# Copying the value sums of three head groups on ScalarE instead of VectorE, and normalising group 2 by DMA and GpSimd

## The chip, the cores and the metric

One Trainium2 chip; the kernel runs as one program on 8 of its cores, each with its own data and without any exchange. The metric is the device time in microseconds of the slowest core. TensorE, VectorE, ScalarE and GpSimd each run their own instructions in program order and wait for one another through semaphores; SyncE here only issues DMAs, also in order.

## The reference, cut to what matters

```python
x = x + attention(layernorm(x))      # batch 2, 2048 tokens, width 256, 16 heads of 16, causal
x = x + moe(layernorm(x))            # 8 routed experts (top 2), 2 shared halves
x = x + gate_block(layernorm(x))
x = x + moe(layernorm(x))
# attention, per head:
att = softmax(where(causal, q @ k.T * hd**-0.5, min))
y = att @ v                          # then all heads side by side, @ W_proj
```

## The kernel before, in words

Each core owns every fourth query of one batch (512 queries) and sees all 2048 keys of that batch. The 16 heads are worked in four groups of four (g = 0 to 3). A group takes 16 steps, one for each block of 128 keys, so the attention loop has 64 steps (k = 0 to 63, NSTEP = 64, KT = 16); at = k % 16 is the step's place in its group. Because of the causal mask a step has fewer query columns the later it stands in its group.

A step goes round the engines: TensorE computes the scores of the four heads (`scores`, L986 or L989, keys by queries), ScalarE takes the exponential (L787 in two halves, L782 in one from at = 8 on), GpSimd clears the masked corner (`affine_select`, L636), and two steps later TensorE multiplies the result with the values (`values`, L1006; in group 3 L1010 and L1013, into two banks). The values carry a column of ones, so row 16 of each head's 32 rows holds the softmax's denominator. Beside this, TensorE and VectorE find the row maxima of the next group (`max_item` L966, `take_max` L1294 and L1297; three PSUM banks in turn), at places written out in `SLOTS`. None of these is left in the last 16 steps. ScalarE and GpSimd split the expert weights into a high and a low part (`piece_high` L690, `split_piece` L574) at the steps in `PREP`; steps 57 to 62 hold such pieces.

When a group's 16 steps are done, its sums stand in the PSUM bank `po`, and the next group's first `values` (two steps into that group) must wait until they are copied to `osb` (semaphore `s_oc`). Then they are normalised:

- groups 0 and 1: VectorE copies (`outputs`, L1316, at = 1 of the next group, in the middle of the step's maxima); SyncE moves the denominators into 128 x 16 with four DMAs (`sums_out`, L498); VectorE takes the reciprocal (L1370, at = 5); SyncE moves them back with four more (`sums_back`, L506); VectorE spreads them over the rows with a shuffle (L1325, at = 8); GpSimd multiplies (L645, at = 10); ScalarE makes the high part `ah` (L797, at = 12); GpSimd the low part `al` (L648, at = 13).
- group 2: VectorE does all of it alone at k = 49: copy, a reciprocal over the full 128 x 512 (L1319), shuffle, multiply (L1331), and after ScalarE's high part at at = 6 the low part (L1336).
- group 3: VectorE does it in two halves of 256 columns, straight from PSUM. The first half starts when step 55 has been multiplied with the values; ScalarE's high part stands after step 59 (`last_high`).

The output projection is added to x as TensorE finds time: `HALF_OUT_AT` puts the first half's product of group 0 at k = 47, of group 1 at k = 48, of group 2 at k = 58 and of group 3 at k = 61. `project_out` waits for `s_al`, the count of low parts. All later work on the first half of the queries (residual, layer norm, routing, the first expert) begins with the product at k = 61.

SyncE's queue at the end of a group g is: wait for the group's last scores, `sums_out(g)`, load one expert (768 KB; two of them, 4 and 5, after group 2), `sums_back(g)`. For group 2 the two sums steps are absent.

Of the kernel before, what the change touches and what calls it, by code (L numbers as in the profile page):

```python
# [13 lines left out]
CH = 512  # L14
# [3 lines left out]
KT = N // P  # L18
# [16 lines left out]
NG = H // HPG  # L35
# [53 lines left out]
NSTEP = NG * KT  # L89
# [35 lines left out]
SLOTS = stream_slots()  # L125
# [15 lines left out]

F_COPY, F_RECIP, F_SPREAD, F_SCALE, F_HIGH, F_LOW = 1, 5, 8, 10, 12, 13

COPY_AFTER = 2


F_HIGH_NEXT = 6
HALF_HIGH_AT = NSTEP - 5
HALF_OUT_AT = {NSTEP - KT - 1: 0, NSTEP - KT: 1, NSTEP - 6: 2, NSTEP - 3: 3}

# [27 lines left out]
def build(nc, xk_in, xq_in, krow_in, live_in, wqkv_in, uqkv_in, sqkv_in, wproj_in, uproj_in, sproj_in,  # L178
# [3 lines left out]
    ACT = mybir.ActivationFunctionType  # L182
# [7 lines left out]
    with ctx:  # L190
# [222 lines left out]
        def _(sp):  # L413
# [79 lines left out]
            def sums_out(g):  # L493
                sp.wait_ge(s_oc, g + 1)
                if g > 0:
                    sp.wait_ge(s_rg, g * HPG * 16)
                for h in range(HPG):
                    sp.dma_start(dsum[32 * h:32 * h + 32, :], osb[32 * h + HD:32 * h + HD + 1, :].rearrange(  # L498
                        "o (s t) -> o s t", s=32)).then_inc(s_dg, 16)

            def sums_back(g):
                sp.wait_ge(s_rd, g + 1)
                if g > 0:
                    sp.wait_ge(s_sh, g)
                for h in range(HPG):
                    sp.dma_start(rden[32 * h:32 * h + 1, :].rearrange("o (s t) -> o s t", s=32),  # L506
                                 dsum[32 * h:32 * h + 32, :]).then_inc(s_rg, 16)
# [14 lines left out]
            for g in range(NG - 1):  # L522

                sp.wait_ge(s_s2, (g + 1) * KT * 2)
                if g == 0:
                    load_queries(NG - 1)
                if g < NG - 2:
                    sums_out(g)
                for e in KEYS_FREE[g]:
                    load_expert(e)  # L530
                if g < NG - 2:
                    sums_back(g)

            sp.wait_ge(s_s2, NSTEP * 2)
            load_expert(6)
# [13 lines left out]
        def _(pool):  # L549
# [81 lines left out]
            for k in range(NSTEP):  # L631
                j = k % KT

                pool.wait_ge(s_ex2, 2 * k + 2)
                block_ = pr[k % PRING][:, :, QB * j:QB * j + QB]
                pool.affine_select(out=block_, in_=block_, compare_op=ALU.is_ge, fill=0.0, base=SEEN,  # L636
                                   pattern=[[0, HPG], [CPB, QB]], channel_multiplier=-1).then_inc(s_msk, 1)
                if k == NSTEP - 2:
                    inverse_std(NSEQ)
                if k in PREP:  # L640
                    split_piece(PREP[k])
                g, at = k // KT - 1, k % KT
                if 0 <= g < NG - 2 and at == F_SCALE:
                    pool.wait_ge(s_sh, g + 1)
                    pool.tensor_tensor(rdb[:, :], osb[:, :], rdb[:, :], ALU.mult).then_inc(s_am, 1)  # L645
                if 0 <= g < NG - 2 and at == F_LOW:
                    pool.wait_ge(s_ah, g + 1)
                    pool.tensor_tensor(al[g][:, :], rdb[:, :], ah[g][:, :].bitcast(f32), ALU.subtract).then_inc(s_al, 1)  # L648

# [22 lines left out]
        def _(act):  # L672
# [83 lines left out]
            def transposed_max(i):  # L756
                g = STREAM[i][0]
                if g > 0:

                    act.wait_ge(s_m[g - 1], 16)  # L760
                act.wait_ge(s_mt, g + 1)
                act.activation(mneg_t[:, :], ring[i % RING][0:HPG * QT, 0:P], ACT.Copy).then_inc(s_mts, 1)
                act.wait_ge(s_mts, g + 1)
                act.dma_start(qp[g % RING][MROW:ROWS, :, :].rearrange("o h (i q) -> o (h i) q", q=P).bitcast(f32),
                              mneg_t[:, :].bitcast(f32)).then_inc(s_m[g], 16)

            def last_high(half):
                cols = slice(half * HALF, (half + 1) * HALF)
                act.wait_ge(s_am, NG + half)
                act.activation(ah[NG - 1][:, cols], rdb[:, cols], ACT.Copy).then_inc(s_ah, 1)  # L770

            transposed_max(STREAM.index((0, "turn")))

            act.wait_ge(s_sig, 16)
            for k in range(NSTEP):
                w0, _ = from_col(k % KT)
                if k >= PRING:
                    act.wait_ge(s_pv, k - PRING + 1)
                if k % KT >= JOINED:
                    act.wait_ge(s_s2, 2 * k + 2)  # L780
                    joined = ps2[k % KT % 2][:, :, :].rearrange("p r (s c) -> p (r s) c", c=MINW)
                    act.activation(pr[k % PRING][:, :, w0:CH], joined[:, :, w0 - CH + MINW:MINW],  # L782
                                   ACT.Exp, scale=exp_scale[:, 0:1]).then_inc(s_ex2, 2)
                else:
                    for r in range(2):
                        act.wait_ge(s_s2, 2 * k + r + 1)
                        act.activation(pr[k % PRING][:, 2 * r:2 * r + 2, w0:CH], ps2[r][:, :, w0:CH],  # L787
                                       ACT.Exp, scale=exp_scale[:, 0:1]).then_inc(s_ex2, 1)
                for i in SLOTS[k]:
                    if STREAM[i][1] == "turn":  # L790
                        transposed_max(i)
                if k in PREP:
                    piece_high(PREP[k])
                g, at = k // KT - 1, k % KT
                if g >= 0 and at == (F_HIGH if g < NG - 2 else F_HIGH_NEXT):
                    act.wait_ge(s_am, g + 1)
                    act.activation(ah[g][:, :], rdb[:, :], ACT.Copy).then_inc(s_ah, 1)  # L797
                if k == HALF_HIGH_AT:
                    last_high(0)
# [400 lines left out]
        def _(dve):  # L1200
# [82 lines left out]
            def take_max(i):  # L1283
                g, b = STREAM[i]
                if b == "turn":
                    if g == NG - 1:
                        group_maxima(g)
                    return
                s, c, h = BANKS[b]
                if b == 0 and g >= 2:  # L1290
                    dve.wait_ge(s_pm, g - 1)
                dve.wait_ge(s_s1, maxes_before(i) + 1)
                if c == s:
                    dve.tensor_tensor_reduce(out=ring[i % RING][:, :], in0=ring[i % RING][:, :], in1=mask_max[:, :], scale=1.0, scalar=-3e38,  # L1294
                                             op0=ALU.add, op1=ALU.max, accum_out=part[g % 2][:, h, s, c:c + 1]).then_inc(s_mx, 1)
                else:
                    dve.tensor_reduce(part[g % 2][:, h, s, c:c + 1], ring[i % RING][:, :], AX.X, ALU.max).then_inc(s_mx, 1)  # L1297
                if b == 0 and g > 0:
                    group_maxima(g - 1)
# [8 lines left out]

            def outputs(g):
                dve.wait_ge(s_pv, (g + 1) * KT)
                if g > 0:

                    dve.wait_ge(s_am, g)
                dve.tensor_copy(osb[:, :], po[:, :]).then_inc(s_oc, 1)  # L1316

            def sums(n, cols, src):
                dve.reciprocal(rden[:, cols], src).then_inc(s_rd, 1)  # L1319

            def spread(n, cols, row):
                if 0 < n < NG - 1:

                    dve.wait_ge(s_al, n)
                dve.stream_shuffle(rdb[:, cols], rden[:, cols], [row] * 32).then_inc(s_sh, 1)  # L1325
# [32 lines left out]
                max_and_norm(i)  # L1358
            for k in range(NSTEP):
                g, at = k // KT - 1, k % KT  # L1360
                for i in SLOTS[k][:COPY_AFTER]:
                    take_max(i)
                if 0 <= g < NG - 2 and at == F_COPY:
                    outputs(g)
                for i in SLOTS[k][COPY_AFTER:]:
                    take_max(i)
                if 0 <= g < NG - 2:
                    if at == F_RECIP:
                        dve.wait_ge(s_dg, (g + 1) * HPG * 16)
                        dve.reciprocal(dsum[:, :], dsum[:, :]).then_inc(s_rd, 1)  # L1370
                    if at == F_SPREAD:
                        dve.wait_ge(s_pconst, 1)
                        dve.wait_ge(s_rg, (g + 1) * HPG * 16)
                        spread(g, slice(0, CH), 0)
                if k == OUT_LOW_AT:
                    dve.wait_ge(s_wph, 1)
                    dve.scalar_tensor_tensor(wpl[:, :, :], wp_raw[:, :, :], scl2[:, 1:2], wph[:, :, :].bitcast(f32),
                                             ALU.mult, ALU.subtract).then_inc(s_wpl, 1)
                if k == NSTEP - KT + F_COPY:

                    outputs(g)
                    dve.wait_ge(s_oc, g + 1)
                    sums(g, slice(0, CH), osb[:, :])
                    scaled(g, slice(0, CH), osb[:, :])
                    low(g, slice(0, CH))


            def half_cols(half):
                return NG - 1 + half, slice(half * HALF, (half + 1) * HALF)
# [246 lines left out]
```

## Time and profile before

| | us |
|---|---|
| median of 3 runs (lowest, highest) | 415.81 (414.87, 418.42) |
| the profiled execution, its own time | 416.16 |
| its span, first to last instruction, core 4 (the slowest) | 414.4 |
| spans of all 8 cores | 408.1 to 414.4 |
| TensorE busy | 383.5 (93%) |
| VectorE / ScalarE / GpSimd busy | 270.1 / 215.7 / 149.8 |

The attention loop runs from about 85 to 209 us on core 4, and the experts from there to the end. About 1.8 us lie outside the span. Start times below are us from the span's start on core 4. An engine's busy share says little here, since every step passes through four engines; what counts is which of them a step waits for last.

### The profile page before, as it was taken

The page shows a single profiled execution, that of the slowest core. Times are in us where ns is not written, and L with a number is a line of the kernel's source. Part 1 is how long each engine was busy: PE and PEld are TensorE (multiplying, and loading weights), DVE is VectorE, ACT ScalarE, POOL GpSimd, SP SyncE. Part 2 cuts the span into 40 slices and gives each one's busy share as a digit, 9 for nine tenths or more (in the row PEclk, how much of TensorE's full clock was granted, in tenths as well). Part 3 has the DMA queues.
Part 4 walks back from the last instruction along what each step waited for, and adds up shares of the span by engine and source line. Part 5 has one row for each costly group of instructions (what it writes and reads, how often), then busy time and mean ns, then how long its engine had stood idle before and what let it go on. Part 6 is the DMA issues. An engine that isn't in the chain of part 4 may idle for free.

```text
span 414.4 us, 7447 instructions; the slowest of 8 cores (408.1 to 414.4 us)
## 1 busy us (share of the span) xinstructions
PE 383.5 (93%) x2774; PEld 309.1 (75%) x2774; DVE 270.1 (65%) x658; ACT 215.7 (52%) x381; POOL 149.8 (36%) x215
## 2 busy tenths in 40 slices
PE   0769899899999999999889799999999999999996
PEld 0558679365455455455479699899999999999995
DVE  2476766988888888732546875486954769554433
ACT  3567510067777777778728353535445363543330
POOL 8273231414423624621647820031332314322231
PEclk9989987579999999989969899999999999999999
DMA  7766558089312002040091000000000000000000
GB/s 201 188 186 218 192 162 164 1 235 203 92 39 78 1 4 79 2 153 2 0 258 66 0 2 2 0 2 0 2 2 0 2 2 0 2 2 25 2 2 25
DMA packets 13927, 26.87 MB, mean 65 GB/s; under 512 B 3227, under 2 KB 7668, under 8 KB 13300
## 3 DMA queue, kind: packets, MB, share of 16 engines
q1 hardware_dynamic: 13282, 26.22, 22.9%
q8 instruction: 22, 0.36, 0.4%
q10 hardware_dynamic: 610, 0.18, 0.3%
q14 instruction: 13, 0.11, 0.1%
HBM read 18.99 MB, written 5.78 MB: 60 GB/s over the span
## 4 chain that ended last, share of the span: by engine, by line
PE 70%; DVE 15%; ACT 5%; DMA 4%; issue 3%; POOL 1%; SPq 1%; DVEq 0%; ACTq 0%
PE bank L966 9%; PE ps L872 8%; PE ps L873 8%; PE ps L874 8%; PE bank L1006 6%; PE bank L872 6%; PE ps L989 5%; PE bank L874 5%; PE bank L873 5%; DMA xs<-xk_in 4%; DVE part L1297 3%; PE ps L986 3%; PE ps L937 1%; DVE bank L1294 1%; PE bank L1152 1%
## 5 line engine op out<-in xcount | busy, mean ns | idle before, releaser
L872 PE MATMUL ps<-xtf,whi 128*128 128x256 f32 x320 | 91.4, 286 | 0.3 <-DVE hf L1533 0.3
L873 PE MATMUL ps<-xtf,whi 128*128 128x256 f32 x320 | 90.8, 284 | 0.0
L874 PE MATMUL ps<-xtf,w_lo 128*128 128x256 f32 x320 | 90.8, 284 | 0.0
L669 POOL TENSOR_TENSOR hh<-hf,hh 128x512 fp32r<-128x512 f32 x30 | 39.4, 1312 | 118.3 <-ACT hh L848 118.3
L966 PE MATMUL bank<-kp,qp 97*128 97x512 f32 x160 | 68.4, 468 | 3.5 <-DVE part L1297 1.8
L1297 DVE TENSOR_REDUCE part<-bank 128x1 f32<-128x512 f32 x96 | 61.4, 685 | 10.8 <-PE bank L966 10.6
L787 ACT ACTIVATE pr<-ps,exp_scale 128x1024 f32<-128x1024 f32 (+7 forms) x64 | 55.9, 924 | 20.6 <-PE ps L989 20.2
L872 PEld LDWEIGHTS ps<-xtf,whi 128*128 128x128 f32 x320 | 61.8, 193 | 0.9 <-DVE hf L1533 0.7
L873 PEld LDWEIGHTS ps<-xtf,whi 128*128 128x128 f32 x320 | 61.7, 193 | 0.0
L874 PEld LDWEIGHTS ps<-xtf,w_lo 128*128 128x128 f32 x320 | 61.6, 193 | 0.0
L1533 DVE SCALAR_TENSOR_TENSOR hf<-ps,b,sil 128x256 f32<-128x256 f32 x80 | 34.9, 478 | 39.2 <-PE ps L874 26.1
L848 ACT ACTIVATE hh<-hf 128x512 fp32r<-128x512 f32 x40 | 25.3, 632 | 65.9 <-DVE hf L1533 65.9
L966 PEld LDWEIGHTS bank<-kp,qp 97*128 97x128 f32 x160 | 31.6, 206 | 26.4 <-DVE part L1297 14.7
L574 POOL TENSOR_TENSOR w_lo<-w_raw,whi 128x256 fp32r<-128x256 f32 x60 | 44.5, 758 | 11.7 <-ACT whi L690 11.5
L1452 DVE SCALAR_TENSOR_TENSOR x<-bank,gate,x 128x256 f32<-128x256 f32 x80 | 34.9, 478 | 20.9 <-PE bank L874 20.8
L636 POOL TENSOR_SCALAR_AFFINE_SELECT pr<-pr 128x128 f32<-128x128 f32 x64 | 20.5, 323 | 76.4 <-ACT pr L787 59.9
L872 PE MATMUL bank<-whi,hh 128*128 128x256 f32 x160 | 47.3, 296 | 0.6 <-DVE x L1452 0.6
L1294 DVE CUSTOM_DVE_ANT_0 bank<-bank,mask_max 128x512 f32<-128x512 f32 x64 | 43.0, 712 | 6.8 <-PE bank L966 6.5
L838 ACT ACTIVATE sil<-ps,b 128x256 f32<-128x256 f32 x80 | 33.3, 467 | 26.4 <-PE ps L874 26.2
L873 PE MATMUL bank<-w_lo,hh 128*128 128x256 f32 x160 | 45.8, 286 | 0.0
L874 PE MATMUL bank<-whi,hh 128*128 128x256 f32 x160 | 45.7, 286 | 0.0
L989 PE MATMUL ps<-qp,kp 98*128 98x512 f32 (+7 forms) x128 | 36.9, 376 | 1.1 <-DMA qp<-mneg_t 0.5
(199 smaller groups left out, 670.3 us busy)
## 6 DMA issues: line engine op xcount, KB each, us to landing
w_raw<-wffn_in SPq DMA_DIRECT2D x10, 768.0 KB, 5.5
kp<-k_split SPq DMA_DIRECT2D x9, 512.0 KB, 10.6
k_split<-kst SPq DMA_DIRECT2D x8, 512.0 KB, 3.6
xs<-xk_in SPq DMA_DIRECT2D x4, 512.0 KB, 11.5
qp<-q_split SPq DMA_DIRECT2D x24, 64.0 KB, 5.1
kp<-kst SPq DMA_DIRECT2D x24, 64.0 KB, 2.1
q_split<-kst SPq DMA_DIRECT2D x2, 512.0 KB, 3.7
wq<-wqkv_in SPq DMA_DIRECT2D x3, 256.0 KB, 9.4
```

The lines of the kernel that those rows point to most:

```text
L574: pool.tensor_tensor(piece_of(wlo, wd_lo, piece), piece_of(wraw, wd_raw, piece), piece_of(whi, wd_hi, piece).bitcast(f32), ALU.subtract).t ...
L669: pool.tensor_tensor(hh[u % HRING][1][:, :, :], hf[u % 2][:, :, :], hh[u % HRING][0][:, :, :].bitcast(f32), ALU.subtract).then_inc(s_hlo, 1)
L787: act.activation(pr[k % PRING][:, 2 * r:2 * r + 2, w0:CH], ps2[r][:, :, w0:CH], ACT.Exp, scale=exp_scale[:, 0:1]).then_inc(s_ex2, 1)
L872: pe.matmul(out_ap, lh, rh, start=start, stop=False)
L873: pe.matmul(out_ap, lh, rl, start=False, stop=False)
L874: return pe.matmul(out_ap, ll, rh, start=False, stop=stop)
L966: pe.matmul(psum[:, :], qp[g % RING][0:MROW, query_place(h), s * P:(s + 1) * P], kp[0:MROW, (HPG * g + h) // 2, c * CH:(c + 1) * CH], star ...
L989: mm = pe.matmul(ps2[r][:, s, c0:CH], keys_, qp[g % RING][0:ROWS, query_place(2 * r + s), c0:CH], start=True, stop=True)
L1294: dve.tensor_tensor_reduce(out=ring[i % RING][:, :], in0=ring[i % RING][:, :], in1=mask_max[:, :], scale=1.0, scalar=-3e38, op0=ALU.add, o ...
L1297: dve.tensor_reduce(part[g % 2][:, h, s, c:c + 1], ring[i % RING][:, :], AX.X, ALU.max).then_inc(s_mx, 1)
L1452: i = dve.scalar_tensor_tensor(xs_, py[u % 2][:, t * D:(t + 1) * D], gate[ph % 2][:, t, e:e + 1], xs_, ALU.mult, ALU.add)
L1533: i = dve.scalar_tensor_tensor(hf[u % 2][:, k, :], ps2[u % 2][:, 1, k * HALF:(k + 1) * HALF], b13[:, 1, KC * e + k:KC * e + k + 1], sil[u ...
```

## The change: what it does

Three things. `outputs` moves from VectorE to ScalarE, for groups 0, 1 and 2; it stands at at = 1 after the step's exponential. Group 2 leaves its own way and takes that of groups 0 and 1, with earlier places: reciprocal at 4, shuffle at 7, GpSimd's multiply at 7, ScalarE's high part at 8, GpSimd's low part at 9 (k = 52, 55, 55, 56, 57). SyncE issues `sums_out(2)` ahead of the loads of experts 4 and 5 and `sums_back(2)` behind them. Two waits are added on VectorE: `sums` waits for the shuffle before it, and the first half of group 3 waits in `spread` until group 2's low part is made (it overwrites `rdb`, which that part reads).

```diff
+def places(g):
+    return (F_RECIP, F_SPREAD, F_SCALE, F_HIGH, F_LOW) if g < NG - 2 else (4, 7, 7, 8, 9)
@@ SyncE
-                if g < NG - 2:
-                    sums_out(g)
+                sums_out(g)
                 for e in KEYS_FREE[g]:
                     load_expert(e)
-                if g < NG - 2:
-                    sums_back(g)
+                sums_back(g)
@@ GpSimd
-                if 0 <= g < NG - 2 and at == F_SCALE:
+                if g >= 0 and at == places(g)[2]:
                     pool.wait_ge(s_sh, g + 1)
                     pool.tensor_tensor(rdb[:, :], osb[:, :], rdb[:, :], ALU.mult).then_inc(s_am, 1)
-                if 0 <= g < NG - 2 and at == F_LOW:
+                if g >= 0 and at == places(g)[4]:
                     pool.wait_ge(s_ah, g + 1)
                     pool.tensor_tensor(al[g][:, :], rdb[:, :], ah[g][:, :].bitcast(f32), ALU.subtract).then_inc(s_al, 1)
@@ ScalarE
+            def outputs(g):
+                act.wait_ge(s_pv, (g + 1) * KT)
+                if g > 0:
+                    act.wait_ge(s_am, g)
+                act.activation(osb[:, :], po[:, :], ACT.Copy).then_inc(s_oc, 1)
-                if g >= 0 and at == (F_HIGH if g < NG - 2 else F_HIGH_NEXT):
+                if g >= 0 and at == F_COPY:
+                    outputs(g)
+                if g >= 0 and at == places(g)[3]:
@@ VectorE
-            def outputs(g):
-                ...
-                dve.tensor_copy(osb[:, :], po[:, :]).then_inc(s_oc, 1)
             def sums(n, cols, src):
+                dve.wait_ge(s_sh, n)
                 dve.reciprocal(rden[:, cols], src).then_inc(s_rd, 1)
             def spread(n, cols, row):
-                if 0 < n < NG - 1:
+                if 0 < n < NG:
                     dve.wait_ge(s_al, n)
-                for i in SLOTS[k][:COPY_AFTER]:
+                for i in SLOTS[k]:
                     take_max(i)
-                if 0 <= g < NG - 2 and at == F_COPY:
-                    outputs(g)
-                for i in SLOTS[k][COPY_AFTER:]:
-                    take_max(i)
-                if 0 <= g < NG - 2:
-                    if at == F_RECIP:
+                if g >= 0:
+                    if at == places(g)[0]:
-                    if at == F_SPREAD:
+                    if at == places(g)[1]:
-                if k == NSTEP - KT + F_COPY:
-                    outputs(g)
-                    dve.wait_ge(s_oc, g + 1)
-                    sums(g, slice(0, CH), osb[:, :])
-                    scaled(g, slice(0, CH), osb[:, :])
-                    low(g, slice(0, CH))
```

## Rows read from the trace of the kernel before

**Rows 1.** Chain that ended last, start of group 1: start us, us, piece.
```profile
120.89 0.60 DVE osb L1316
122.14 0.50 PE bank L966
```
**Rows 2.** Timeline, same place: start, us, engine, line, op, count, idle before.
```profile
119.14 2.01 ACT L787 ACTIVATE pr<-ps,exp_scale 128x960 f32<-128x960 f32 x2 [0.19 <-PE ps L989]
...
121.34 0.57 PE L989 MATMUL ps<-qp,kp 98*128 98x448 f32 x2
...
122.14 0.50 PE L966 MATMUL bank<-kp,qp 97*128 97x512 f32 x1 [0.23 <-DVE part L1297]
...
124.78 1.80 ACT L787 ACTIVATE pr<-ps,exp_scale 128x832 f32<-128x832 f32 x2 [1.21 <-PE ps L989]
```
**Rows 3.** Timeline, start of group 2.
```profile
152.99 0.57 PE L989 MATMUL ps<-qp,kp 98*128 98x448 f32 x2
...
153.81 0.50 PE L966 MATMUL bank<-kp,qp 97*128 97x512 f32 x1 [0.24 <-DVE part L1297]
```
**Rows 4.** Timeline, start of group 3.
```profile
182.46 0.69 DVE L1316 COPY osb<-bank 128x512 f32<-128x512 f32 x1 [8.33 <-PE bank L1006]
...
183.19 3.35 DVE L1319 RECIPROCAL rden<-osb 128x512 f32<-128x512 f32 x1
...
184.23 1.10 PE L1010 MATMUL bank<-pr,vt 128*32 128x256 f32 x8
...
187.27 3.63 ACT L787 ACTIVATE pr<-ps,exp_scale 128x832 f32<-128x832 f32 x4 [1.93 <-PE ps L989]
```
**Rows 5.** Tile rdb: durations ns min/median/max, first and last start us.
```profile
L797 ACT ACTIVATE ah<-rdb x3: 627/629/632, 144.7 to 194.4; 128x512 fp32r<-128x512 f32 x3
L645 POOL TENSOR_TENSOR rdb<-osb,rdb x2: 1269/1274/1278, 142.7 to 174.3; 128x512 f32<-128x512 f32 x2
L648 POOL TENSOR_TENSOR al<-rdb,ah x2: 1278/1284/1290, 146.2 to 177.1; 128x512 fp32r<-128x512 f32 x2
```
**Rows 6.** Timeline, steps 54 to 58 of group 3.
```profile
194.36 0.63 ACT L797 ACTIVATE ah<-rdb 128x512 fp32r<-128x512 f32 x1
...
196.31 0.31 POOL L636 TENSOR_SCALAR_AFFINE_SELECT pr<-pr 128x128 f32<-128x128 f32 x1 [1.47 <-ACT pr L787]
...
197.89 1.01 ACT L782 ACTIVATE pr<-ps,exp_scale 128x896 f32<-128x896 f32 x1 [0.19 <-PE ps L986]
...
198.80 0.41 ACT L690 ACTIVATE whi<-w_raw 128x256 fp32r<-128x256 f32 x1
198.81 0.28 PE L872 MATMUL bank<-wph,ah 128*128 128x256 f32 x1
...
199.29 0.74 POOL L574 TENSOR_TENSOR w_lo<-w_raw,whi 128x256 fp32r<-128x256 f32 x1
```
**Rows 7.** Timeline, group 3's low part and its product at step 61.
```profile
202.30 0.76 DVE L1336 TENSOR_TENSOR al_last<-rdb,ah_last 128x256 fp32r<-128x256 f32 x1 [1.07 <-ACT ah_last L770]
...
203.20 0.36 PE L872 MATMUL bank<-wph,ah_last 128*128 128x256 f32 x1 [0.61 <-DVE al_last L1336]
```
**Rows 8.** SyncE's timeline at group 0's end; landing times of DMAs issued 82 to 120 us, 177 to 179 us.
```profile
121.51 2.43 SPq L498 DMA_DIRECT2D dsum<-osb  x4
```
```profile
dsum<-osb SPq DMA_DIRECT2D x8, 2.0 KB, 1.7
...
gb<-gb_in SPq DMA_DIRECT2D x1, 8.0 KB, 17.4
```
```profile
DMA to landing us min/median/max: 4.3/5.1/5.8
```
**Rows 9.** Windows, core 4: us, PE, PEld, DVE, ACT, POOL busy (count), PEclk, DMA share, GB/s.
```profile
184.00:188.00 4.00, 4.00 (x33) 2.17 (x36) 3.92 (x4) 2.02 (x3) 0.31 (x1) 0.60 0.00 0
...
208.00:212.00 4.00, 3.70 (x22) 3.01 (x23) 2.76 (x5) 1.51 (x4) 1.92 (x4) 0.50 0.90 206
```
**Rows 10.** Timeline, GpSimd's corner of step 45.
```profile
173.12 1.18 POOL L636 TENSOR_SCALAR_AFFINE_SELECT pr<-pr 128x128 f32<-128x128 f32 x1 [0.49 <-ACT pr L782]
```

More of the change, by code:

```diff
@@ L142 @@
 F_COPY, F_RECIP, F_SPREAD, F_SCALE, F_HIGH, F_LOW = 1, 5, 8, 10, 12, 13
-COPY_AFTER = 2
-F_HIGH_NEXT = 6
+def places(g):
+    return (F_RECIP, F_SPREAD, F_SCALE, F_HIGH, F_LOW) if g < NG - 2 else (4, 7, 7, 8, 9)
 HALF_HIGH_AT = NSTEP - 5
@@ L1307, in max_and_norm @@
                     sig_steps[SIG_DVE[i]]()
-            def outputs(g):
-                dve.wait_ge(s_pv, (g + 1) * KT)
-                if g > 0:
-                    dve.wait_ge(s_am, g)
-                dve.tensor_copy(osb[:, :], po[:, :]).then_inc(s_oc, 1)
             def sums(n, cols, src):
+                dve.wait_ge(s_sh, n)
                 dve.reciprocal(rden[:, cols], src).then_inc(s_rd, 1)
             def spread(n, cols, row):
-                if 0 < n < NG - 1:
+                if 0 < n < NG:
                     dve.wait_ge(s_al, n)
```

## The prediction

> **What bounds the kernel now.** The page comes first: TensorE is busy for 93% of the span, but in the attention loop every step is passed round four engines, so the shares settle nothing. I read the chain of waits in order of time and looked up each place where the change puts a hand. At the starts of groups 1 and 2 the chain runs through VectorE: maxima, then the copy of the sums with 0.60 us, then the next maximum, and only then TensorE's next maximum product [rows 1]. At the start of group 3 it does not: VectorE has been idle for 8.33 us when it copies group 2's sums, and the copy and the long reciprocal run beside TensorE and ScalarE [rows 4]. At the end of group 3 the chain goes from ScalarE's exponential through group 3's high and low parts on VectorE to TensorE's product at step 61, before which TensorE stood idle for 0.61 us [rows 7]; from there through residual, statistics and layer norm it has no slack until the first expert. So there are two kinds of place: two where a VectorE copy is on the path, and the tail from about 196 us on, where any delay of TensorE's steps goes straight to the end.
>
> **Groups 0 and 1: the copy leaves VectorE (a gain).** VectorE loses one 0.60 us piece at each of two places. TensorE cannot use all of it. The maximum product that waits starts at 122.14, and ahead of it stand the two score products of step 18, started at 121.34 and themselves held by ScalarE's exponential of step 17, which ends at 119.14 + 2.01 = 121.15 [rows 2]. The array was idle for 0.23 us before the product, and the ends of products are modelled, the next one usually starting well before the last one's end; so the gain lies between 0.23 and 0.60 us. I take 0.4, the middle. The second place has the same picture (0.24 us idle, scores at 152.99, product at 153.81) [rows 3]: 0.4 again. The copy now stands on ScalarE behind the exponential of step 17, some 0.6 us; its bounds are the nearest ScalarE pass of 128 x 512, 0.63 us [rows 5], and the copy on VectorE, 0.69 us [rows 4]. It delays step 18's exponential by about 0.4 us, and before step 19's exponential ScalarE waits 1.21 us for TensorE [rows 2], which hides it. Were that cover gone it would cost 0.6 us each. `osb` is ready at about 121.8, before the 122.14 from which TensorE needs `po` again. SyncE's DMAs start 0.3 us later, and the reciprocal stands four steps on: nothing. Sum: -0.8 us, bounds -1.2 and -0.4.
>
> **Group 2, its first half: off VectorE, nothing gained.** 0.69 + 3.35 us and the shuffle, multiply and low part leave an engine that has no maxima left and was idle [rows 4]. Nobody waited for them, so they are worth nothing. ScalarE's copy (0.6 us) comes right after the exponential of step 49 at about 183.3; the bank is needed for the product at 184.23, and ScalarE then waits 1.93 us for TensorE before the exponential at 187.27 [rows 4]. Hidden: 0, at most 0.6 on a core whose TensorE was quicker there. The high part no longer stands at at = 6, where it held step 55's exponential (0.63 us at 194.36 [rows 6]); TensorE gives the scores only a little sooner, so this returns 0 to 0.6 us, I take 0.2.
>
> **Group 2, the DMAs.** SyncE: `sums_out` behind the copy at 184.0, four issues in 2.43 us [rows 8], so 186.4; the last lands 1.7 us after its issue [rows 8], near 187.6 to 188.1. Expert loads 4 and 5 are queued behind it and so issued some 9 us later than before, at 186.5 and 187.1. Before, this pair landed 4.3 and 5.8 us after issue [rows 8], so now by about 191 and 193; expert 4's first piece is wanted at 198.80 [rows 6]. Covered, by 7 us. VectorE's small reciprocal is done at 188.4, and the four DMAs back are issued by 190.9. They are in SyncE's queue behind 1.5 MB, and this trace shows small transfers on that queue waiting for big ones: 8 KB took 17.4 us to land behind the key loads [rows 8]. I therefore let them land with the last expert, 193 to 194.5. The shuffle (0.8 us) is then done by 195.3. GpSimd reaches its multiply at step 55, after the corner at 196.31. One us to spare: 0.
>
> **Group 2, the second half: the cost.** Here GpSimd's and ScalarE's order is new, and I follow it from the rows of steps 55 to 58 [rows 5, 6]:
> - GpSimd: corner of step 55 ends 196.62, multiply 1.27 → 197.89.
> - ScalarE: high part behind the exponential of step 56, waits for the multiply, 0.63 → 198.52. Step 57's exponential, started at 197.89 before, now runs from there, 1.01 → 199.53, then the weight piece 0.41 → 199.94.
> - GpSimd: corner of step 57 meanwhile, then the low half of that piece (it needs ScalarE's) 0.74 → 200.7, and only behind it group 2's low part, 1.28 → 202.0.
> - TensorE: the product of group 2 at step 58 started at 198.81; it waits for the low part, so now 202.1. That is 3.3 us.
>
> Queued behind this wait on TensorE are the values of step 56, the scores of step 59, and everything after. ScalarE has done step 58's exponential and waits for step 59's scores; GpSimd, step 58's corner; VectorE's new wait in `spread` ends at 202.0 as well, which is 1.7 us later than its shuffle was, but the high part of group 3's first half only comes after step 59's exponential, near 205, so that wait is behind the other. Step 61's product, which started at 203.20 with 0.61 us idle before it [rows 7], comes near 206.4, and the tail has nothing that takes it up. So +3.3 us; bounds 2.7 (the 0.61 us of idle absorbed) and 3.9 (the 0.6 us of the hidden copy not hidden).
>
> One place where a rule speaks. GpSimd's corner took 1.18 us instead of 0.31 while VectorE ran a pass over two SBUF tiles [rows 10], and group 3's low part took 0.76 us [rows 7]. The Trainium skill, "SBUF — State Buffer", section "SBUF: two separate sides", says that VectorE and GpSimd share a port pair as an exclusive lock and that the loser waits for the whole instruction. By it GpSimd's two new passes could hold VectorE up, but VectorE is waiting during both; what it would alter here is at most the low part's length, some 0.3 us, and the sum above does not use it.
>
> **The clock.** TensorE's granted clock was 0.60 of full speed at 184 to 188 and 0.50 at 208 to 212 [rows 9], in both places after stretches in which it had stood waiting. The new wait is another such stretch of about 2.6 us, ahead of some 4 us of steps in which TensorE is the path. If those ran at half clock: eight value products of 256 columns took 1.10 us at the low clock [rows 4]; I estimate 1.7 us for these steps together. Bounds 0 and 1.7, and since only some waits are followed by a fall, I take +0.5.
>
> **Sum.** Against the profiled execution: 416.16 - 0.8 - 0.2 + 3.3 + 0.5 = 419.0. The median of the runs is 0.35 below that execution: 418.6 us, 0.7% slower. What a measurement of this kernel can tell from no change is about 1%, 4.2 us, so this is most likely "the same", with a sign.
>
> **Rivals.**
> 1. *The low part is in time, and only the gain is left.* It needs GpSimd's multiply and the pieces not to hold each other up, or the tail to have slack (for instance if the first expert waited for weights rather than for x). For it: the same way has been free in groups 0 and 1. Against: there TensorE asks for the low part 18 and 3 steps after GpSimd makes it, here one step after. Time: 415.8 - 1.0 = 414.8.
> 2. *The DMAs back are late (slower).* Place: GpSimd's wait for the shuffle at step 55. From 196.6 on each us of lateness holds the corner of step 56, with it TensorE's values, and again the low part: it decides as soon as the last of the four lands after about 195.8. If that is 3 us later than the 194.5 taken, at 197.5, the price is 1.7 us: 418.6 + 1.7 = 420.3. The experts would have to take 10 us from issue to landing; the pair took 4.3 and 5.8 [rows 8].
> 3. *The clock falls in the new wait's wake on the slowest core and stays low into the layer norm.* The full 1.7 and a part of the first expert's products: +2.1 over my forecast, 420.7.
> 4. *The change does nothing that can be seen*: ScalarE's copies cost what VectorE's did, and TensorE arrives late at step 58 anyhow: 415.8.
>
> **How the numbers follow.** Forecast 0.60 (416.9 to 419.9 by its bounds), rival 1 0.10, rival 2 0.08, rival 3 0.17, rival 4 0.05. The range from 416.0 to 421.3 leaves out rival 1, most of rival 4 and the far end of 2 and 3. Faster by over 1% (below 411.7) needs something that no row shows: 0.02. Slower by over 1% (above 420.0): rivals 2 and 3 for the most part and the edge of the forecast, 0.24. Within: 0.74.
>
> **What the profile of the changed kernel would show.** If right: the product of group 2 (L872 with `ah`) at step 58 with an idle of about 2.5 us or more before it, released by GpSimd's `al`; GpSimd's low part standing behind a weight piece; TensorE's maximum products at the starts of groups 1 and 2 about 0.4 us closer to the scores; no waiting of GpSimd for the shuffle. Wrong would be: no idle before that product; GpSimd idle at step 55 until VectorE's shuffle (rival 2); or ScalarE's copies followed by late scores in steps 18, 34 and 51, which would undo the gain.

## The result and the profile after

The changed kernel takes 420.4 us (median of 6 runs, 419.27 to 421.03); the kernel before 416.04 us in the same 6 rounds. The ratio is 1.0107 with a 95% interval of 1.0066 to 1.0148: slower by about 4.5 us. The range of 416.0 to 421.3 holds it; the forecast of 418.6 was 1.8 us short. Every ratio here leaves out the runs in which cores of one half of the chip ran some per cent longer at a lower granted clock than the rest.

Spans of the profiled execution are 414.4 to 419.3 us (408.1 to 414.4 before). The slowest core, 3, entered group 1 about 5 us later than the others, so the slowest core alone says little about the loop. I therefore split each core's trace at six instructions and took the difference of their starts, in both kernels: the first exponential of group 1, of group 2 and of group 3, TensorE's first product of group 2 in the output projection (k = 58), its first product of group 3 (k = 61), and the first product of the routing logits. Means over the 8 cores, us:

| stretch | before | after | difference |
|---|---|---|---|
| up to group 1 | 116.30 | 115.83 | -0.47 |
| group 1's 16 steps | 31.53 | 31.11 | -0.42 |
| group 2's 16 steps | 30.77 | 30.25 | -0.52 |
| group 3 to the product of group 2, k = 58 | 18.17 | 21.37 | +3.20 |
| from there to the product of group 3, k = 61 | 4.39 | 6.24 | +1.85 |
| from there to the logits | 8.25 | 9.19 | +0.94 |
| logits to the end | 202.00 | 202.06 | +0.06 |
| span | 411.41 | 416.05 | +4.64 |

The first row is not touched by the change: group 1 starts anywhere between 113 and 121 us over the kernels here. The rest adds up to the loss, and each row can be found in the trace.

Start of group 1, changed kernel, core 3 (answers to [rows 1, 2]). The copy is ScalarE's, 0.60 us, right behind the exponential; the maximum product of step 18 starts 0.41 us after the scores ahead of it (125.15 and 125.56) instead of 0.80, with no idle ahead of it:
```profile
124.86 0.60 ACT L778 ACTIVATE osb<-bank 128x512 f32<-128x512 f32 x1
...
125.15 0.57 PE L999 MATMUL ps<-qp,kp 98*128 98x448 f32 x2
125.34 1.92 ACT L795 ACTIVATE pr<-ps,exp_scale 128x896 f32<-128x896 f32 x2
...
125.56 0.39 PE L976 MATMUL bank<-kp,qp 97*128 97x512 f32 x1
```
In the chain of waits no VectorE piece stands there any more; it goes from the scores through the last maximum product to the values, all on TensorE:
```profile
125.31 0.41 PE ps L999 x2
125.72 0.23 PE bank L976
125.95 1.00 PE bank L1016 x8
```
Group 3 up to step 55, same core (answers to [rows 4]). Copy, four DMAs, two loads, reciprocal, four DMAs back, and a shuffle that waits for them:
```profile
186.05 0.60 ACT L778 ACTIVATE osb<-bank 128x512 f32<-128x512 f32 x1
...
186.53 3.85 ACT L795 ACTIVATE pr<-ps,exp_scale 128x896 f32<-128x896 f32 x4
186.71 2.40 SPq L501 DMA_DIRECT2D dsum<-osb  x4
...
189.15 1.04 SPq L494 DMA_DIRECT2D w_raw<-wffn_in  x2
...
190.29 0.25 DVE L1370 RECIPROCAL dsum<-dsum 128x16 f32<-128x16 f32 x1 [13.40 <-DMA dsum<-osb]
...
190.58 2.39 SPq L509 DMA_DIRECT2D rden<-dsum  x4
...
196.20 0.01 DVE L1329 LOAD_MASK_SELECT rdb<-rden  x1 [5.65 <-DMA rden<-dsum]
```
Steps 55 to 61, same core (answers to [rows 6, 7]). Read it by engine: GpSimd multiplies (197.86), ScalarE makes the high part (199.17), then GpSimd does the corner of step 57, its weight piece, and only then the low part (201.76); TensorE has waited 2.64 us when its product starts at 203.17:
```profile
197.86 1.28 POOL L646 TENSOR_TENSOR rdb<-osb,rdb 128x512 f32<-128x512 f32 x1
...
199.17 0.63 ACT L807 ACTIVATE ah<-rdb 128x512 fp32r<-128x512 f32 x1
...
200.77 0.31 POOL L637 TENSOR_SCALAR_AFFINE_SELECT pr<-pr 128x128 f32<-128x128 f32 x1 [1.12 <-ACT pr L790]
...
201.09 0.72 POOL L575 TENSOR_TENSOR w_lo<-w_raw,whi 128x256 fp32r<-128x256 f32 x1
...
201.76 1.26 POOL L649 TENSOR_TENSOR al<-rdb,ah 128x512 fp32r<-128x512 f32 x1
...
203.17 0.36 PE L882 MATMUL bank<-wph,ah 128*128 128x256 f32 x1 [2.64 <-POOL al L649]
...
208.19 0.42 PE L882 MATMUL bank<-wph,ah_last 128*128 128x256 f32 x1
```
The clock behind it, core 0 (windows, columns as in [rows 9]): there the granted clock falls to the lower of its two levels, 1.2 GHz, during the wait and stays there for the whole way to the product of group 3:
```profile
197.00:201.00 4.00, 1.92 (x10) 1.56 (x14) 1.00 (x4) 1.00 (x2) 2.90 (x4) 0.57 0.00 0
201.00:205.00 4.00, 4.00 (x29) 1.51 (x21) 0.75 (x1) 2.11 (x5) 1.04 (x2) 0.50 0.00 0
```
All eight cores show 0.50 to 0.52 for a 4 us stretch between 203 and 211 us; before, all eight were at 1.00 from 200 to 204. On core 3 the fall came later: 1.00 at 200 to 204, 0.62 at 204 to 208, and group 3's product followed after 5.0 us, where the other seven cores took 6.42.

On cores 0, 4 and 7 the idle is not 2.64 but 3.27, 3.99 and 2.95 us. There GpSimd's multiply waited for the shuffle, and the shuffle for the DMAs back, which I call late DMAs below; core 4:
```profile
193.51 1.27 POOL L646 TENSOR_TENSOR rdb<-osb,rdb 128x512 f32<-128x512 f32 x1 [1.32 <-DVE rdb L1329]
...
198.82 0.55 PE L882 MATMUL bank<-wph,ah 128*128 128x256 f32 x1 [3.99 <-POOL al L649]
```
The landing times of the two expert loads ahead of those DMAs differ with it: on core 3, which did not wait, and on core 4:
```profile
DMA to landing us min/median/max: 4.3/5.0/5.6
```
```profile
DMA to landing us min/median/max: 6.1/6.9/7.7
```

### The profile page after: what moved, and what is told of

It reads as the page before. It is cut to its first block, busy times and chain, and to the rows that moved or that the text cites. A ratio compares the mean times of both kernels' runs of the same rounds, so it can differ in the third digit from the quotient of the medians.

```text
span 419.3 us, 7460 instructions; the slowest of 8 cores (414.4 to 419.3 us)
## 1 busy us (share of the span) xinstructions
PE 382.3 (91%) x2774; PEld 308.0 (73%) x2774; DVE 263.5 (63%) x653; ACT 217.3 (52%) x384; POOL 152.2 (36%) x217
## 4 chain that ended last, share of the span: by engine, by line
PE 71%; DVE 12%; ACT 5%; DMA 5%; issue 3%; POOL 1%; SPq 1%; DVEq 0%; ACTq 0%
PE bank L976 10%; PE ps L882 8%; PE ps L884 8%; PE ps L883 8%; PE ps L999 6%; PE bank L1016 6%; PE bank L882 6%; PE bank L884 5%; PE bank L883 5%; DMA xs<-xk_in 4%; PE ps L996 3%; PE bank L1023 1%; DVE bank L1304 1%; PE ps L947 1%; PE bank L1162 1%
```

## The experiments

The same six instructions were used in every profile. Medians over the 8 cores, us; "to k = 61" counts from the product of group 2, and the last column is the ratio to the kernel before with its interval:

| | group 1 | group 2 | to k = 58 | to k = 61 | to logits | ratio |
|---|---|---|---|---|---|---|
| before | 31.49 | 30.78 | 17.99 | 4.39 | 8.19 | |
| changed | 31.12 | 30.24 | 21.09 | 6.42 | 9.19 | 1.0107 (1.0066, 1.0148) |
| e1 copies alone | 31.25 | 30.24 | 18.27 | 4.39 | 8.67 | none |
| e2 product at step 60 | 31.16 | 30.25 | 21.11 (to k = 60) | 2.21 | 8.20 | 0.9956 (0.9916, 0.9996) |
| e3 low part first | 31.21 | 30.29 | 20.37 | 5.67 | 8.81 | 1.0137 (1.0083, 1.0190) |
| e4 wait filled | 31.19 | 30.22 | 18.27 (to the fill) | 7.92 (from the fill) | 8.20 | 1.0046 (1.0006, 1.0087) |
| e5 DMAs back first | 31.11 | 30.27 | 18.70 | 4.39 | 8.20 | 0.9992 (0.9940, 1.0044) |
| e6 copies 0 and 1 alone | 31.11 | 30.29 | 17.99 | 4.39 | 8.67 | 0.9949 (0.9919, 0.9980) |
| e7 group 2's way alone | 31.77 | 30.77 | 21.10 | 6.42 | 8.95 | 1.0160 (1.0102, 1.0219) |
| e8 the way in time | 31.02 | 30.27 | 18.72 | 4.47 | 8.19 | 0.9898 (0.9778, 1.0018) |

The whole times scattered more than for the changed kernel: beside e1 to e4 the kernel before ran between 413.8 and 452.2 us. Where neither a fall of the clock nor a late DMA stands in them, the stages repeat to 0.1 us from core to core; group 1 alone varies by up to 0.4 us to either side of its median. So the stages decide, and the ratios support.

**e1, the copies alone.** Group 2 goes back to VectorE, ScalarE keeps all three copies.
```diff
-    return (F_RECIP, F_SPREAD, F_SCALE, F_HIGH, F_LOW) if g < NG - 2 else (4, 7, 7, 8, 9)
+    return (F_RECIP, F_SPREAD, F_SCALE, F_HIGH, F_LOW) if g < NG - 2 else (-1, -1, -1, 6, -1)
     # sums_out, sums_back for g < NG - 2 only; on VectorE again:
+                if k == NSTEP - KT + F_COPY:
+                    dve.wait_ge(s_oc, g + 1)
+                    sums(...); scaled(...); low(...)
```


> ScalarE makes all three copies as in the change, but group 2 is normalised by VectorE alone, as before. Theory (a copy on VectorE's path at two places; the loss is all in group 2's new way): groups 1 and 2 keep the 0.4 and 0.5 us that they gained, the product of group 2 at step 58 has no idle before it, TensorE's clock does not fall at 203 to 211 us on most cores: 0.9 us under the kernel before, so 415.1. Rival (ScalarE's copies hold the exponentials up and are part of the loss): group 3's steps up to 58 take over 0.5 us longer than before, and the time is 416.5 or more.

Four runs had a median of 422.2 us (414.3 to 451.0) beside 418.4 us of the kernel before: no verdict by time. By stages: groups 1 and 2 keep their gain, the 3.1 us and the slow steps 58 to 61 are gone. Not expected: 18.27 instead of 17.99 us up to step 58. Missed: I had expected no fall of the clock at 203 to 211 us on most cores. It came in the layer norm on 6 of 8 (8.67 against 8.19 us to the logits), where the kernel before had one on cores 1, 4 and 6 and lost time by it up to the logits on core 4 alone. One core took 35.4 us for group 1 (last section).

**e2, the product asked for later.**
```diff
-HALF_OUT_AT = {NSTEP - KT - 1: 0, NSTEP - KT: 1, NSTEP - 6: 2, NSTEP - 3: 3}
+HALF_OUT_AT = {NSTEP - KT - 1: 0, NSTEP - KT: 1, NSTEP - 4: 2, NSTEP - 3: 3}
```


> The changed kernel with group 2's product asked for at step 60 instead of 58. Theory (TensorE's wait at step 58 is the cost, and its clock falls because of it): no idle of 2.6 us at step 58, at most 0.5 us at 60; VectorE's shuffle of group 3's first half still waits for group 2's low part, ScalarE's high part for it, about 1 us later than before; no fall of the clock at 203 to 211 us on most cores: about 416, 4 us under the changed kernel. Rival (the new way is late as a whole, VectorE's added wait alone would have brought the same delay): the product at step 61 is as late as in the changed kernel, 26 us after group 3's first exponential, and the time stays within 1.5 us of it.

TensorE waits 0.67 us at step 60 (0.5 at most was expected). VectorE's shuffle still waits for the low part, 1.33 us on core 0, and ScalarE's high part 1.04 us for VectorE:
```profile
200.84 0.01 DVE L1329 LOAD_MASK_SELECT rdb<-rden  x1 [1.33 <-POOL al L649]
```
```profile
201.81 0.42 ACT L771 ACTIVATE ah_last<-rdb 128x256 fp32r<-128x256 f32 x1 [1.04 <-DVE rdb L1335]
```
Group 3 up to the product at step 61 takes 23.3 us, against 22.4 before and 27.5 changed. With one place moved by two steps the loss is gone and the kernel is 1.5% faster than the change (0.9956 against 1.0107). The theory holds; the rival, that the added wait on VectorE alone would bring the delay, is out: all that is left is 0.9 us, the copy's 0.28 and the 0.67 at step 60 among it. By stages e2 takes as long as the kernel before; that its ratio lies 0.4% under it is not accounted for.

**e3, the low part ahead of the weight piece of step 57.**
```diff
-                if k in PREP:
+                if k in PREP and k != NSTEP - KT + 9:
                     split_piece(PREP[k])
     ... (the low part)
+                if k == NSTEP - KT + 9:
+                    split_piece(PREP[k])
```


> The changed kernel with GpSimd's low part of group 2 ahead of the weight piece of step 57 instead of behind it. Theory (the low part's lateness passes to TensorE one for one): the low part comes 0.7 us sooner, the idle before the product at step 58 is 1.9 instead of 2.64 us, and if the clock still falls the time is 0.7 us under the changed kernel, 419.7; if the shorter wait spares the clock on most cores, up to 3 us more. Rival (the end is set by ScalarE's high part or by SyncE's DMAs, not by GpSimd's order): no change in idle or time.

The idle shrinks to 1.93 us on five cores, one for one with the 0.7 us of the piece; on the other three the DMAs were late and it is 2.08 to 2.58. Behind it the cores part: on three (idle 1.92, 1.93 and 2.08) the clock stays up and the way to step 61 takes 4.46 us, on three (1.93, 1.92 and 2.44) it is down all the way and takes 6.42. Cores 3 and 2:
```profile
202.21 0.36 PE L884 MATMUL bank<-wph,ah 128*128 128x256 f32 x1 [1.93 <-POOL al L649]
```
```profile
202.00:206.00 4.00, 3.79 (x36) 2.14 (x36) 1.12 (x4) 1.66 (x4) 2.50 (x6) 1.00 0.00 0
```
```profile
198.66 0.55 PE L884 MATMUL bank<-wph,ah 128*128 128x256 f32 x1 [1.93 <-POOL al L649]
```
```profile
199.00:203.00 4.00, 4.00 (x25) 1.93 (x24) 0.52 (x2) 0.76 (x2) 1.16 (x3) 0.50 0.00 0
```
The whole time did not show the gain (1.0137, an interval that overlaps that of the changed kernel); of the time's prediction nothing can be said.

**e4, the wait filled with products.**
```diff
                 if k in HALF_OUT_AT:
+                    if HALF_OUT_AT[k] == 2:
+                        for _ in range(22):
+                            pe.matmul(proj_ps[0][0], ah[0][:, 0:P], wph[:, 0, :], start=False, stop=False)
                     project_out(0, [HALF_OUT_AT[k]])
```


> The changed kernel with 22 more products of 256 columns ahead of TensorE's wait at step 58 (they add group 0's product again to the first 128 queries, so the residual is another one; all later work has the same shape). At 0.12 us each they fill the 2.64 us of waiting. Theory (the clock falls in the wake of the idle, which costs 2.0 us from step 58 to 61 and 0.9 us behind): TensorE's product of group 2 starts when it did, 21.1 us after group 3's first exponential, but the clock stays at 1.00 for the next 4 us and the time from there to group 3's product is 4.4 instead of 6.4 us: 417.5 to 418.5. Rival (steps 58 to 61 are slow because GpSimd and ScalarE are behind by their weight pieces, and the clock has its own reasons): 6.4 us stays, and the time is 420 or more.

The clearest of all. The extra products change the residual, so this kernel is a probe and computes another result. Core 1: the fill takes 2.77 us, the product of group 2 starts when it would have anyway (18.28 + 2.85 = 21.1 us after group 3's first exponential), and group 3's comes 4.48 us later instead of 6.42:
```profile
194.68 2.77 PE L1090 MATMUL bank<-wph,ah 128*128 128x256 f32 x22
197.53 0.36 PE L882 MATMUL bank<-wph,ah 128*128 128x256 f32 x1
...
202.01 0.36 PE L882 MATMUL bank<-wph,ah_last 128*128 128x256 f32 x1 [0.62 <-DVE al_last L1343]
```
Core 0 of this kernel, to be compared with core 0 of the changed one above: the clock stays at 1.00.
```profile
197.00:201.00 4.00, 2.58 (x24) 1.85 (x23) 0.89 (x3) 1.38 (x3) 3.24 (x5) 1.00 0.00 0
201.00:205.00 4.00, 3.38 (x36) 2.05 (x36) 0.83 (x2) 3.06 (x7) 2.38 (x6) 1.00 0.02 4
```
From the product of group 2 to that of group 3 all eight cores take 4.45 to 4.47 us. By whole times the twenty-two extra products bring the ratio from 1.0107 to 1.0046; these two intervals overlap, so this alone would not show the gain. Steps 58 to 61 were slow because of the clock, and the clock fell because TensorE stood still. On cores 0, 2, 5 and 6 the DMAs back were late again and 1.3 to 1.6 us of waiting followed the fill; the clock stayed up there too.

**e5, the DMAs back ahead of the expert loads.**
```diff
+                if g == NG - 2:
+                    sums_back(g)
                 for e in KEYS_FREE[g]:
                     load_expert(e)
-                sums_back(g)
+                if g < NG - 2:
+                    sums_back(g)
-    ... else (4, 7, 7, 8, 9)
+    ... else (4, 5, 5, 6, 7)
```


> The changed kernel with group 2's four DMAs back ahead of the loads of experts 4 and 5, and its places moved to reciprocal 4, shuffle and multiply 5, high part 6, low part 7. Theory (the new way costs time only because its low part is made behind step 57's corner and weight piece, one step before TensorE asks for it, and on some cores because the DMAs back land behind the expert loads): the shuffle runs 2 us sooner on every core and GpSimd never waits for it, the low part is made at step 55, no idle before the product at step 58, 18.3 us from group 3's first exponential to it and 4.4 from it to group 3's product: 0.7 us under the kernel before. Rival (the expert loads, now 4 us later still, come too late for step 57's piece, or the small DMAs are slow by themselves): ScalarE waits for its weight piece at step 57 or VectorE's shuffle stays where it was, and 1 us or more is lost against the kernel before.

VectorE waits 3.68 to 3.71 us between reciprocal and shuffle on all eight cores, where it had been 5.65 to 7.8 us: the small DMAs are quick when nothing big is ahead of them. That is rival 2's mechanism, shown by its removal. The expert's piece at step 57 was not held up. But the multiply was now asked for 0.6 us too early (core 0), and this seems to have passed through ScalarE's high part (0.42 us of waiting) to the steps, 18.70 instead of 18.27 us; the two differences agree, and no run takes them apart:
```profile
191.06 1.28 POOL L649 TENSOR_TENSOR rdb<-osb,rdb 128x512 f32<-128x512 f32 x1 [0.60 <-DVE rdb L1332]
```
So against 18.3 us and 0.7 us under the kernel before: 18.7, and the same time (0.9992). My places were one step too early.

**e6, ScalarE copies for groups 0 and 1, VectorE for group 2.**
```diff
-                if g >= 0 and at == F_COPY:
+                if 0 <= g < NG - 2 and at == F_COPY:
                     outputs(g)
     # rest as e1, VectorE's copy at k == NSTEP - KT + F_COPY
```


> ScalarE copies the sums of groups 0 and 1 alone; group 2 is as in the kernel before, its copy on VectorE too. Theory (two copies on VectorE's path are worth 0.9 us together; ScalarE's copy in group 3 costs 0.3 us): groups 1 and 2 take 31.1 and 30.25 us, group 3 takes 18.0 us to its product at step 58 where ScalarE's third copy made it 18.3: 0.9 us under the kernel before. Rival (the 0.3 us come from something else in the change, such as the added waits on VectorE): 18.3 us stays.

17.99 us to step 58: ScalarE's third copy did cost 0.28 us in e1. The ratio is 0.9949, 0.9919 to 0.9980: half a per cent faster than the kernel before. The stages account for only a part of these 2.1 us: 0.9 is gained in groups 1 and 2, and 0.5 of it is given back up to the logits, where the clock fell on all eight cores (8.67 us; three of eight before). Why it fell on more cores here and in e1 than before stays open. Of the versions here only this one and e2 have intervals that lie below both kernels.

**e7, group 2's way alone.**
```diff
     # VectorE copies all groups at F_COPY, behind the first two maxima; the rest as changed
```


> Group 2 goes by DMA and GpSimd as in the change, but VectorE makes all three copies, where it made them before. Theory: groups 1 and 2 lose their gain (31.5 and 30.8 us), the idle before the product at step 58 stays 2.6 us or more, the clock falls behind it on most cores: 0.9 us above the changed kernel less 0.3 for the copy in group 3, so 5 us above the kernel before. Rival (the gain in groups 1 and 2 came from elsewhere): 31.1 and 30.25 us stay.

Group 2 back at 30.77 us and group 1 at 31.77: the gain came from the copies. On five cores the idle is 2.94 us and the product comes after 21.10 us, as in the changed kernel: without the 0.28 us of ScalarE's copy TensorE arrives sooner, and the low part does not. So in the changed kernel the third copy costs nothing; it stands inside the wait.
```profile
199.12 0.36 PE L880 MATMUL bank<-wph,ah 128*128 128x256 f32 x1 [2.94 <-POOL al L649]
```
1.0160 is above the changed kernel's 1.0107, as it should be, though the intervals overlap. By time the loss is 6.7 us where 5 were expected. On cores 3, 6 and 7 the way to step 58 was 22.4 to 22.5 us. This was not late DMAs, since GpSimd's multiply did not wait for the shuffle there, but a fall of the clock inside group 3, such as core 4 of the kernel before has at 184 to 188 [rows 9]: 0.82 at 184 to 188 and 0.76 at 188 to 192 us on core 3.

**e8, the way in time.** e5 with places 4, 6, 6, 7, 8 and VectorE's copy for group 2.

> Group 2 by DMA and GpSimd with its DMAs back ahead of the expert loads and places reciprocal 4, shuffle and multiply 6, high part 7, low part 8; ScalarE copies groups 0 and 1, VectorE group 2. Theory (the way is free when each step stands where its input has arrived and the low part two steps ahead of TensorE; ScalarE's third copy cost 0.3 us, the shuffle asked for too soon at step 53 cost 0.4 us): 31.1, 30.25, 18.0 and 4.4 us for the stages, so 0.9 us under the kernel before, the same as with group 2 left on VectorE. Rival (the pass on GpSimd costs something wherever it stands): 18.3 us or more to the product at step 58.

A miss. 18.72 us to step 58, with 0.57 us of idle before the product: the low part of step 56 ends at 195.95 and TensorE asks at about 195.5.
```profile
194.67 1.28 POOL L652 TENSOR_TENSOR al<-rdb,ah 128x512 fp32r<-128x512 f32 x1
```
```profile
196.09 0.36 PE L885 MATMUL bank<-wph,ah 128*128 128x256 f32 x1 [0.57 <-POOL al L652]
```
The clock stayed up behind it on all cores (4.47 and 8.19 us). The high and the low part one step sooner (4, 6, 6, 6, 7) were not run, so whether this way can be had for nothing is left open. I would not expect it to beat e6, since what it takes from VectorE there nobody waits for.

## Why the prediction was right or wrong, step by step

- **The copies of groups 0 and 1: right, in mechanism and size.** -0.8 us was forecast within -1.2 and -0.4; -0.42 and -0.52 came, and e7 takes them away again. Group 1's own scatter is nearly as large as its 0.42; e1 to e6 and e8 all repeat it.
- **Group 2 off VectorE is worth nothing: right.** By stages e6, which leaves it there, loses nothing up to step 58 (17.99 us).
- **ScalarE's copy in group 3 hidden: right by another cover.** 0 was taken and 0 to 0.6 allowed. The steps do lose 0.28 us by it (e1 against e6), but in the changed kernel the wait at step 58 takes that up (e7). The cover I had named was not there: I read its 1.93 us of waiting on core 4, whose clock was at 0.60 just there [rows 9]. Core 1 before, at full clock, waited only 0.62 us, and with the copy of 0.60 us ScalarE's four exponentials from 186.53 on run without a gap (above):
```profile
183.44 3.59 ACT L787 ACTIVATE pr<-ps,exp_scale 128x832 f32<-128x832 f32 x4 [0.62 <-PE ps L989]
```
- **The high part gone from step 54 gives 0.2 us: wrong.** It gives nothing: e1, with the high part at step 54, and e4, without it, both take 18.27 us.
- **The DMAs back land in time: right on five cores of eight.** On three the loads ahead of them took longer and 0.3 to 1.35 us were added, rival 2 in part. Its deciding point was well placed (about one us to spare), its 0.08 too low a chance for something that was seen on three cores of the changed kernel, one of e2, three of e3 and four of e4.
- **The wait at step 58: right.** Place, releaser and order on GpSimd are as written. 3.3 us was forecast; on the median core the product comes 3.10 us later. That 3.3 less the 0.2 of the line above makes 3.1 as well is luck, since the 0.2 was not there. e2 and e3 each move the wait as the theory says, and e4 fills it.
- **The clock: the term that failed.** It was put at +0.5 us with a bound of 1.7. It came to 1.85 us up to step 61 and 0.94 from there to the logits, 2.8 together, and there was some of it on every core. The price of the slow steps was nearly right: 1.7 us was estimated for steps 58 to 61, and 2.0 was paid where the clock was down all the way (6.42 against 4.39). Two things were wrong. I took less than a third of it because only some waits had been followed by a fall, and this one, a full stop of 2.6 us, was followed by one on all eight cores. And the forecast let the fall end at step 61, where it reached into the layer norm. Of the 0.94 us there, e1 and e6, which have no such wait, show 0.3 on the mean too, so not all of it need belong to the wait. Rival 3, with its 2.1 us above the forecast, describes what happened and had 0.17.
- **The range.** The forecast's own bounds, 416.9 to 419.9, are narrower than the bounds of its terms, which add up to 416.7 and 421.0, and the measured 420.4 lies outside the first pair. The range held because rival 3 had been given room in it.
- **The shared port.** The low part of group 3 took 0.75 us again (0.76 before), beside a weight piece on GpSimd, so nothing changed there and no run tells more. The rule of the Trainium skill ("SBUF — State Buffer", "SBUF: two separate sides"), that VectorE and GpSimd share a port pair which one of them holds for its whole instruction, was not used in the sum.

The sum of what was measured by row, -0.9 + 3.2 + 2.8 = +5.1 us, less the 0.5 us by which the part before group 1 happened to be shorter, is the 4.6 us between the mean spans.

## What to carry to other kernels

When a step is moved to a slower but idle engine, write down for each of its pieces the moment at which the input is there and the moment at which the consumer asks, with everything that is queued ahead of it on that engine; here 0.7 us of a weight piece and one step of order made an in-order TensorE stop. A stop of TensorE can be paid twice: in this kernel 2.6 us of it cost about another 2.8 us at the lower clock. And a busy engine is relieved only where the chain passes through it: three copies left VectorE, two of them were worth 0.9 us, and the third cost 0.3 where nothing else held the steps up (e1).

## What was not expected of the hardware

- **A filled wait is cheaper than an empty one.** 22 products of 256 columns that nobody needs returned 2.3 us from group 3's start to the logits, by the medians of the stages (36.7 to 34.4 us). Idles of 1.92 to 2.58 us (e3) were followed by a low clock before step 61 on five of eight cores, idles of 2.64 us and more in the changed kernel and in e7 on all eight, those of 1.25 to 1.55 us behind the fill (e4) and of 0.57 us (e8) on none.
- **The same idle can be followed by a fall on one core and not on the next**, as in e3, with identical instructions around it. In the layer norm before the first expert the kernel before had a fall on cores 1, 4 and 6, e2 on two, e1 on six and e6 on all eight.
- **A fall can last long while TensorE is busy.** In three profiles (e1, e3, e5) one core took 35 to 36 us for group 1 instead of 31. On core 5 of e5 TensorE had waited 1.78 us for ScalarE at 112 to 114 us, was then busy throughout, and still had half the clock up to about 131 us:
```profile
113.63 0.39 PE L999 MATMUL ps<-qp,kp 98*128 98x256 f32 x1 [1.78 <-ACT pr L793]
```
```profile
118.00:122.00 4.00, 4.00 (x24) 2.49 (x24) 2.04 (x4) 2.23 (x3) 0.31 (x1) 0.50 0.36 98
122.00:126.00 4.00, 4.00 (x17) 2.81 (x18) 2.69 (x5) 2.20 (x4) 0.31 (x1) 0.50 0.00 0
126.00:130.00 4.00, 4.00 (x16) 2.29 (x15) 2.95 (x7) 2.79 (x5) 0.44 (x2) 0.50 0.03 2
```
What keeps it down for so long was not tried. In all three profiles the fall began before 117 us, while group 1, in whose second step the first changed instruction stands, started at 119.8 us; so the change did not bring it on. Whether ScalarE's copies, which all three have, lengthen it, no run shows. As the slowest core is the metric, one such core sets the time of its run.
